# A graph attention layer: mask loads on another queue as bfloat16, and the row maximum one step ahead

### What does this kernel compute?

```python
Wh = (h @ W).reshape(b, n, H, HD).transpose(0, 2, 1, 3)
e1 = jnp.einsum('bhnd,d->bhn', Wh, a1)
e2 = jnp.einsum('bhnd,d->bhn', Wh, a2)
e = e1[:, :, :, None] + e2[:, :, None, :]
e = jnp.where(adj_mask[:, None, :, :] == 0, -jnp.inf, e)
e = jnp.where(e >= 0, e, ALPHA * e)          # ALPHA = 0.2
h_prime = jnp.einsum('bhij,bhjd->bhid', softmax(e), Wh)
x = layernorm(x + h_prime)                   # then three more layers
```

### Which lines change?

The mask tile becomes bfloat16, its loads move from SyncE's to GpSimd's queue, and layer 0's area shrinks from 83 to 80 KB. `top_lanes` and `top_row` are done at the end of a step for graph group t+4 instead of within the next step; `top_all` and `top_column` move up to where those stood; on ScalarE `copy_shift` and `factors` stand before `evac_sums`.

```diff
-    adj = sb("adj0", [N, RING, NG, N], I32)
+    adj = sb("adj0", [N, RING, NG, N], BF16)
@@ sync: load_adj and its calls removed
-        def load_adj(n, slot):
-            need(sp, s["p"], NG * (n - 3))
-            sp.dma_start(adj[:, slot, :, :], adjt[...]).then_inc(adj_in[slot], 16)
@@ gpsimd
+        def load_adj(n, slot):
+            need(pool, s["p"], NG * (n - 3))
+            pool.dma_start(adj[:, slot, :, :], adjt[:, bass.ds(n * NG, NG), :]).then_inc(adj_in[slot], 16)
...
+        for n in range(2):
+            load_adj(n, n)
         nc.gpsimd.memset(one[:, :], 1.0)
...
             if in2:
+                load_adj(t + 2, a2)
                 high(t + 2, a2)
@@ scalar, step
+            if in3:
+                copy_shift(t + 3, a3)
             if in1:
                 bases(t + 1, a1)
+            if in3:
+                factors(t + 3, a3)
             evac_sums(t, 0)
-            if in3:
-                copy_shift(t + 3, a3)
             if not known(t) or t >= 1:
                 evac_turned(t - 1, c0, 1)
-            if in3:
-                factors(t + 3, a3)
@@ vector
         top_all(2, 2, c_zero)
+        top_lanes(3, 3)
 
         def step(t, slot, lap):
                 weights(t, 0, slot, lap)
             if not known(t) or t + 3 < T:
-                top_lanes(t + 3, a3)
+                top_all(t + 3, a3)
                 weights(t, 1, slot, lap)
-            if not known(t) or t + 3 < T:
-                top_all(t + 3, a3)
             weights(t, 2, slot, lap)
             weights(t, 3, slot, lap)
...
                 statistics(t - 2, c1)
+            if not known(t) or t + 4 < T:
+                top_lanes(t + 4, slot)
@@ tensor
         pe.wait_ge(s["sh"], 3)
+        top_row(3, 3)
...
                 tiles(t + 1, 0, a1)
             if in3:
-                top_row(t + 3, a3)
+                top_column(t + 3, a3)
             scores(t, 3, slot)
             attend(t, 1, slot)
-            if in3:
-                top_column(t + 3, a3)
...
             turn(t, 0)
+            if in4:
+                top_row(t + 4, slot)
@@ layers
-    place0 = Plan(nc, base, [(0, 83 * KB)])
-    place1 = Plan(nc, base, [(0, 24 * KB), (83 * KB, 104 * KB)])
+    place0 = Plan(nc, base, [(0, 80 * KB)])
+    place1 = Plan(nc, base, [(0, 24 * KB), (80 * KB, 101 * KB)])
```

More of the change, by code:

```diff
@@ L351, in load_x @@
             sp.dma_start(xr[:, slot, :, :], x_ngd[:, bass.ds(n * NG, NG), :]).then_inc(x_in[slot], 16)
-        def load_adj(n, slot):
-            need(sp, s["p"], NG * (n - 3))
-            sp.dma_start(adj[:, slot, :, :], adjt[:, bass.ds(n * NG, NG), :]).then_inc(adj_in[slot], 16)
         for n in range(RING):
             load_xt(n, n)
-            if n < 2:
-                load_adj(n, n)
         const.loads(sp)
         for n in range(RING, 2 * RING):
-            if n < RING + 2:
-                load_adj(n - 2, n - 2)
             load_xt(n, n % RING)
             load_x(n - RING, n % RING)
-            if n >= RING + 2:
-                load_adj(n - 2, (n - 2) % RING)
         with sp.Fori(2, T // RING) as i:
@@ L373, in _ @@
                 load_x((i - 1) * RING + r, r)
-                load_adj((i - 1) * RING + r + 2, (r + 2) % RING)
         for n in range(T - RING, T):
             load_x(n, n % RING)
-            if n + 2 < T:
-                load_adj(n + 2, (n + 2) % RING)
     @block.gpsimd
     def _(pool):
+        def load_adj(n, slot):
+            need(pool, s["p"], NG * (n - 3))
+            pool.dma_start(adj[:, slot, :, :], adjt[:, bass.ds(n * NG, NG), :]).then_inc(adj_in[slot], 16)
         def row_side(slot, first, last):
```

### What does the profiler show before the change?

The page is one execution under the profiler, slowest core; times in us unless marked ns, Lnnn a source line. Parts: engine busy times, 40 slices in busy tenths (PEclk is TensorE's granted clock), DMA queues, the critical chain, the costliest instruction groups (busy, mean ns, idle before and its releaser), DMA issues.

```text
span 766.0 us, 25996 instructions
## 1 busy us (share of the span) xinstructions
PE 690.4 (90%) x8452; PEld 511.5 (67%) x8484; DVE 621.2 (81%) x1786; ACT 563.7 (74%) x1270; POOL 384.2 (50%) x583
## 2 busy tenths in 40 slices
PE   5999999999999599899859999789999999999992
PEld 4666666666666477677649999656666666666761
DVE  2788888888889589999978888857878777878866
ACT  3666666667675699999669999647787878777771
POOL 4677777877775335544321111125454646464641
PEclk9999999999999899999969999979999999999996
DMA  7333433433320222223123333301222222222211
GB/s 219 109 112 98 122 109 96 119 102 107 98 70 16 36 27 36 34 34 37 19 56 86 93 83 83 62 8 30 50 55 48 55 48 55 48 55 54 51 50 42
DMA packets 34906, 51.94 MB, mean 68 GB/s; under 512 B 4388, under 2 KB 14376, under 8 KB 34856
## 3 DMA queue, kind: packets, MB, share of 16 engines
q1 hardware_dynamic: 20600, 34.36, 14.5%
q0 software_dynamic: 13968, 16.82, 13.5%
q10 hardware_dynamic: 288, 0.13, 0.1%
HBM read 51.32 MB, written 8.39 MB: 78 GB/s over the span
## 4 chain that ended last, share of the span: by engine, by line
PE 71%; DVE 17%; issue 6%; ACT 4%; DVEq 1%; POOL 0%; DMA 0%; ACTq 0%; SPq 0%; POOLq 0%
PE banks L697 9%; PE banks L1179 7%; PE banks L653 5%; PE banks L684 5%; PE banks L1494 5%; PE banks L1505 4%; PE banks L1478 4%; PE banks L1520 4%; PE banks L1468 4%; PE banks L1473 4%; DVE pp L900 4%; PE banks L1512 3%; PE banks L1187 3%; PE banks L674 3%; PE banks L1462 2%
## 5 line engine op out<-in xcount | busy, mean ns | idle before, releaser
L579 DVE SCALAR_TENSOR_TENSOR pp<-banks,floor,adj 128x1024 f32<-128x1024 f32 x128 | 159.5, 1267 | 4.4 <-PE banks L684 3.6
L1262 POOL TENSOR_TENSOR pp<-pp,adj 128x512 f32<-128x512 f32 x64 | 73.4, 1162 | 134.8 <-ACT pp L1303 134.8
L1303 ACT ACTIVATE pp<-banks,nobound 128x512 f32<-128x512 f32 x128 | 81.4, 695 | 3.4 <-PE banks L1494 1.7
L697 PE MATMUL banks<-pp,yv 128*17 128x128 f32 x2048 | 80.8, 275 | 0.1
L496 ACT COPY rows<-banks 128x640 bf16<-128x640 bf16 x64 | 44.3, 692 | 49.7 <-PE banks L674 49.5
L802 POOL TENSOR_TENSOR yres<-oo,x 128x512 f32 (+1 forms) x32 | 40.8, 1276 | 69.0 <-DVE oo L918 69.0
L1179 PE MATMUL banks<-w2b,xt 128*128 128x256 f32 x256 | 62.1, 387 | 0.0
L1040 POOL DMA_DIRECT2D adj<-in_adj x32 | 17.0, 531 | 80.2 <-ACT sq L1078 80.2
L653 PE MATMUL banks<-w0e,xt 128*128 128x144 f32 x256 | 48.9, 320 | 8.6 <-ACT shift L473 7.1
L829 ACT ACTIVATE x<-yres,nmr,rstd 128x128 f32 (+1 forms) x128 | 55.4, 489 | 0.8 <-DVE nmr L126 0.8
L501 ACT COPY ot<-banks 128x512 f32<-128x512 f32 x64 | 37.5, 585 | 23.0 <-PE banks L697 21.6
(11 more groups left out here) (207 smaller groups left out, 1900.8 us busy)
## 6 DMA issues: line engine op xcount, KB each, us to landing
xt<-in_xt SPq DMA_DIRECT2D x32, 256.0 KB, 2.8
adj<-in_adjt SPq DMA_DIRECT2D x32, 256.0 KB, 2.7
x<-in_x SPq DMA_DIRECT2D x32, 256.0 KB, 2.7
adj<-in_adjt POOLq DMA_DIRECT2D x64, 128.0 KB, 3.0
adj<-in_adj POOLq DMA_DIRECT2D x32, 256.0 KB, 3.0
out_ngd<-yres SPq DMA_DIRECT2D x32, 256.0 KB, 2.0
ident<-in_ident ACTq DMA_DIRECT2D x1, 64.0 KB, 2.2
w0t<-in_w0t SPq DMA_DIRECT2D x1, 64.0 KB, 2.0
```

Source lines behind the costliest of these rows:

```text
L579: nc.vector.scalar_tensor_tensor(pp[:, g], S[g % 2][:, :].rearrange("p (h n) -> p h n", n=N), floor[:, slot:slot + 1], adj[:, slot, g:g + ...
L697: ins = nc.tensor.matmul(O[32 * h:32 * h + w, c:c + N], yv[:, slot % 2, g * H + 4 * half + h, :], pp[:, g, 4 * half + h, :], start=True, s ...
L1262: nc.gpsimd.tensor_tensor(pp[:, slot % 2, h], pp[:, slot % 2, h], adj[:, slot], ALU.mult).then_inc(s["pm"], 1)
L1303: nc.scalar.activation(pp[:, slot % 2, h], S[h][:, :], ACT.Exp, bias=k["nobound"][:, :], scale=SCALE).then_inc(s["p"], 1)
```

### How long did it take before?

| | before |
|---|---|
| median of 3 runs | 771.11 us (770.69 to 776.84) |
| profiled execution | 771.11 us, span 766.0 us |
| TensorE busy (matmul) | 690.4 us, 90% |
| VectorE / ScalarE / GpSimd busy | 621.2 / 563.7 / 384.2 us |
| the same in 100 to 140 us, of 40: TensorE, VectorE, ScalarE, GpSimd | 38.54, 34.09, 27.62, 30.92 us |
| one step of layer 0 (L473 at 146.89, then at 154.16) | 7.27 us |
| VectorE idle ahead of L571, 60 to 220 us | 20.7 us in 22 times |
| one issue of a DMA on GpSimd (L1040) | 531 ns |

### Faster or slower?

Change in run time: +1.2%.

The changed kernel takes 783.29 us (median of 6, 782.19 to 785.19) against 772.89 us before (median of 6, 770.69 to 778.95): 1.0124 times the time before, 95% interval 1.0082 to 1.0165. It is slower by 10.4 us, outside the forecast range of 759 to 774 us. The profiled execution took 782.31 us with a span of 777.4 us, 11.4 us more than the 766.0 before.

The account below looks back on a forecast made before the run. Layer 0's steps were taken as TensorE nearly without pause; -0.24 - 0.18 - 0.15 + 0.55 us is nearly nothing, so steps of 7.2 to 7.3 us, 0 to 3 us won over some 28: 768 us, range 759 to 774.

Parts of the forecast that it names:

- TensorE's pause ahead of the first projection would go: Layer 0, first projection: TensorE's wait for ScalarE's shift copy goes, 0.24 us a step, about 0.4 with the slower projection.
- the maximum ahead of the product would make a new pause: Layer 0: lane maximum of 0.22 us delays the first masking product, so TensorE pauses about 0.55 us before the third scores matmul.
- The other side of the sum: Savings per layer 0 step: 0.24 us pause, 0.18 us slower projection, 0.15 us row matmul moved into the new pause.
- the move of the mask loads: Adjacency loads go to GpSimd's queue, idle 1.6 us a step; an issue takes about 0.53 us: no cost, no gain.
- the mask's type and queue cost nothing in the steps: Masking product's time unchanged with a bfloat16 mask, its 1,024 columns being float32 from PSUM; loads on GpSimd's queue cost nothing.
- a copy some 0.3 us earlier would bring about 759 us: If the projection's second-half copy comes some 0.3 us earlier than worked out, nearly 0.4 us of 28 steps is kept.

### Why was the prediction wrong?

**The main cause.** The kernel is slower because the new order puts VectorE's lane maximum, and the end of its loop, between the copy of the projection and the step's first masking product, and TensorE waits for that product in every step. With the new order alone the kernel took 781.77 us, with the new mask alone 774.74, against 773.59 before; with both it took 783.29. With the copy that the maximum waits for placed 0.29 us earlier, each step became some 0.29 us shorter and the whole took 776.67 us: the cycle scores, sums, transposes, projection, copy, maximum, product, scores sets the step. Steps went from 7.27 to 7.54 us on average, 6.5 us in all; another 4.2 us were lost at the start.

**That TensorE's pause ahead of the first projection would go: right.** It was 5.4 us in 23 steps and is gone from the waits of 60 to 220 us, and so are VectorE's 20.7 us for the row transpose. Its worth was sized as 0.24 + 0.18 us a step, and the move of one line alone, the shift copied ahead of the sums on ScalarE, gave 0.48 us a step (7.27 to 6.79) and 759.37 us. The rest of the change spent that gain.

**That the maximum ahead of the product would make a new pause: right; its size, 0.55 us, was the term that failed.** It stood for the longer way from the copy of the projection to the scores. That way was 1.33 us before (157.10 to 158.43) and is 2.03 to 2.59 us now, 2.22 on average over a lap of four steps: 0.89 us more and not 0.55. The forecast added bare durations, 0.22 and 1.25 us, behind the copy. In the shortest of the four steps the records give copy 0.41, handover 0.03, maximum to product 0.25, product with its record's end 1.29 and 0.05 to TensorE, 0.70 us more than before. Two other steps take 0.10 or 0.11 us longer between copy and scores, and the one at the end of a lap 0.56 us longer. The other side of the sum, scores to copy, was close: 0.57 us shorter by the forecast, 0.62 measured (5.94 to 5.32 us). The two changes, 0.89 less 0.62, make 0.27 us a step, where about nothing was forecast: 7.54 us, where 7.2 to 7.3 was forecast.

**What the forecast put at nothing: the loop end.** VectorE's loop holds four steps and ends exactly between maximum and product. Before, that instant lay in slack: the product was ready 0.9 us before TensorE wanted it. Now every fourth step takes 7.98 us, with 0.81 us from maximum to product against 0.25. With the loop cut one instruction earlier it was 0.44 us: the loop's own instructions, 0.37 us, had gone into VectorE's wait for the copy, and the longer waits of a lap's first product, 0.19 us, stayed. A lap was 0.39 us shorter, while the total was 784.24 us; the traced execution lost 3.6 us at the change of layers, with more time at half clock. The Trainium skill, page "Advanced Engine Details and Errata", section "Control Flow Timing", states about 108 ns for compare-and-branch. This trace has the loop's compare-and-branch at 158.65 us and VectorE's next instruction 0.26 us later, so this one cost more than twice that, and the measurement decides.

**What it also lacked: the start, 4.2 us.** The forecast held the move of the mask loads to be free. In the steps it was, but the loads issued by GpSimd at once delay a small constant that everything needs first: the first copy of the shift came 1.35 us later, and 2.2 us later with the mask alone. The next steps take another 2.85 us. TensorE's granted clock is at half level, 1.2 GHz, from about 22 to 29 us there, and 16 summing matmuls take 1.06 instead of 0.63 us. The slow matmuls appear in every traced kernel with the new order and in none without; what brings them stays open.

**That the mask's type and queue cost nothing in the steps: right.** With them alone the steps were 7.27 to 7.28 us. The product took 1,269 ns with both, against 1,267 before.

**That a copy some 0.3 us earlier would bring about 759 us: wrong.** With the copy 0.29 us earlier the changed kernel took 776.67 us and its steps 7.25 us on average, since the new way from copy to scores was longer than forecast. The 759.37 us came without the new place of the maximum, so it matches the forecast's 759 in number and not in mechanism.

The failed step in one sentence: a cycle whose two sides nearly cancel was summed from durations without handovers and without the loop's end, so the new pause was put at 0.55 us where the way grew by 0.89 us.

### What carries over to other kernels?

When an instruction is moved ahead of another on an in-order engine, follow the whole loop of dependences across the engines, step to step, with start-to-start distances from the trace and not with durations. Then look where each engine's loop ends: here its end cost nothing in slack and 0.56 us once a lap on the cycle. If a change has a part that removes a wait and a part that only makes room for it, measure the first alone: here one moved line was worth 14.4 us and the whole change lost 10.4. Loads that are needed late should not be issued beside the small constants that all engines wait for: here the load of such a constant took 4.38 us instead of 2.08.

### What did the runs show of the hardware that was not expected?

- At the end of VectorE's loop two dependent instructions started 0.81 us apart, against 0.25 us within it. With the loop's end moved to where VectorE waits, 0.44 us were left. The loop's own instructions were 0.37 us of the difference, and the longer waits of the lap's first instruction 0.19 us.
- The change from layer 0 to layer 1, the same work in all kernels, took 37.8 to 38.8 us in five of the eight traces and 40.9, 42.0 and 42.0 us in the others, with TensorE's granted clock at half level in more of the stretches there. A kernel whose layer 0 ended 2.0 us earlier thus entered layer 1 1.6 us later.
- Early in a run the granted clock in the profile can read full while matmuls run slowly: with the new order alone, 16 summing matmuls at 22.41 us took 1.06 us, against 0.63 later, in a stretch for which the clock is given as 1.00.
